# One plan of eight shared PSUM banks, an unrolled order of work and no spare products, in an eight-core vision-and-text layer

**Trace summary.** One profiled execution on the slowest core, in us unless ns is written; L12 is line 12 of the kernel. 1 busy time (PEld: TensorE's weight loads), 2 busy tenths in 40 slices (PEclk: granted clock), 3 DMA queues, 4 the chain that ended last, 5 costly groups with the idle time before them and its releaser, 6 DMA issues.

```text
span 586.2 us, 13679 instructions; the slowest of 8 cores (578.8 to 586.2 us)
## 1 busy us (share of the span) xinstructions
PE 498.2 (85%) x4912; PEld 317.3 (54%) x4912; DVE 362.9 (62%) x1263; ACT 372.9 (64%) x1460; POOL 129.5 (22%) x208
## 2 busy tenths in 40 slices
PE   2448167998999999999999999998999799978966
PEld 2346123634464667566756575666565546544656
DVE  5343187645796579757984798488647853861160
ACT  1003067676677886988698769875987697864212
POOL 3258489230015001500150015001200200020020
PEclk9775655779897999999999999997999799989978
DMA  6412130113101220131013101110111000000000
GB/s 155 143 50 58 30 103 6 33 34 91 45 3 31 80 60 3 37 97 53 4 34 101 51 3 42 49 50 3 38 57 46 16 4 18 14 18 11 20 15 15
DMA packets 34141, 25.21 MB, mean 43 GB/s; under 512 B 6481, under 2 KB 32346, under 8 KB 34074
## 3 DMA queue, kind: packets, MB, share of 16 engines
q1 hardware_dynamic: 33130, 23.50, 13.8%
q10 hardware_dynamic: 944, 0.84, 0.6%
HBM read 10.57 MB, written 2.81 MB: 23 GB/s over the span
## 4 chain that ended last, share of the span: by engine, by line
PE 48%; ACT 20%; DVE 11%; DMA 6%; SPq 6%; POOL 5%; issue 4%; ACTq 0%; DVEq 0%; POOLq 0%
ACT G L1091 10%; PE score L691 8%; PE sums_bank L706 8%; PE work L856 6%; PE work L880 5%; PE sums_bank L716 5%; PE work L804 4%; ACT score L1091 4%; ACT PL L1091 4%; PE work L895 3%; POOL out_sb L566 2%; SPq L456 2%; PE work L915 2%; DMA q_stack<-log_rest 2%; DVE y_sb L1456 2%
## 5 line engine op out<-in xcount | busy, mean ns | idle before, releaser
L1091 ACT ACTIVATE score<-score,neg_r 128x274 f32<-128x274 f32 x216 | 100.3, 468 | 87.0 <-DVE neg_r L1245 85.8
L1245 DVE TENSOR_REDUCE neg_r<-score 128x1 f32<-128x274 f32 x216 | 85.9, 436 | 65.7 <-PE score L691 61.3
L1091 ACT ACTIVATE G<-score,neg_c 128x274 f32<-128x274 f32 x216 | 103.2, 497 | 24.9 <-DVE neg_c L1245 24.9
L691 PE MATMUL score<-k_stack,q_stack 96*128 96x274 bf16 (+1 forms) x384 | 93.3, 307 | 16.8 <-DMA k_stack<-qk_parts 7.4
L1245 DVE TENSOR_REDUCE neg_c<-score 128x1 f32<-128x274 f32 x216 | 83.9, 434 | 29.8 <-PE score L691 28.2
L1091 ACT ACTIVATE PL<-score 128x274 f32<-128x274 f32 x216 | 83.2, 433 | 24.4 <-PE score L691 24.3
L591 POOL TENSOR_TENSOR rstd_b<-mv_b,minus_half 128x3 f32<-128x3 f32 x8 | 7.0, 880 | 314.2 <-DVE mv_b L1400 314.2
L691 PEld LDWEIGHTS score<-k_stack,q_stack 96*128 96x128 bf16 (+1 forms) x384 | 32.8, 101 | 65.4 <-issue 16.5
L895 PE MATMUL work<-tok_w_sb,x_sb 128*128 128x192 f32 (+1 forms) x192 | 42.1, 380 | 16.4 <-DVE row_pad L1236 10.7
L1091 ACT ACTIVATION_READ_ACCUMULATOR PL<-score 128x1 f32 x216 | 52.5, 243 | 0.0
L691 PE MATMUL score<-q_stack,k_stack 99*128 99x274 bf16 x192 | 45.9, 301 | 6.1 <-DMA q_stack<-log_rest 2.8
(11 more groups left out here) (187 smaller groups left out, 916.8 us busy)
## 6 DMA issues: line engine op xcount, KB each, us to landing
x_sb<-in_x SPq DMA_DIRECT2D x7, 588.0 KB, 4.8
q_stack<-qk_parts SPq DMA_DIRECT2D x48, 72.0 KB, 2.7
k_stack<-qk_parts SPq DMA_DIRECT2D x48, 72.0 KB, 2.7
a_spread<-a_rows_dram SPq DMA_DIRECT2D x32, 68.5 KB
k_stack<-qk_parts SPq DMA_DIRECT2D x48, 36.0 KB, 2.1
q_stack<-qk_parts SPq DMA_DIRECT2D x48, 36.0 KB, 2.1
out_tokens<-out_sb SPq DMA_DIRECT2D x8, 192.0 KB
a_rows_dram<-a_row SPq DMA_DIRECT2D x8, 137.0 KB, 2.2
```

The costliest lines, as they stand in the source:

```text
L691: last = nc.tensor.matmul(score[ring][:, 0:S], still[:, h, P * c:P * c + P], move[:, h, 0:S], start=True, stop=True)
L1091: nc.scalar.activation(dst, score[ring][:, 0:S], ACT.Exp, accum_out=total[:, col:col + 1], **bias).then_inc(score_free[ring], 1)
L1245: nc.vector.tensor_reduce((neg_r, neg_c)[phase][:, col:col + 1], tile[:, 0:S], op=ALU.max, axis=AX_X, negate=True).then_inc(max_ready[phas ...
```

**Old kernel.**

- median of 3 runs: 586.33 us
- lowest: 586.07 us
- span of the profiled execution (core 7, the slowest): 586.2 us
- spans of the 8 cores: 578.8 to 586.2 us
- TensorE busy: 498.2 us (85%)
- ScalarE busy: 372.9 us (64%)
- VectorE busy: 362.9 us (62%)
- GpSimd busy: 129.5 us (22%)
- products of the identity, 112 instructions: 22.0 us busy
- mean granted clock of TensorE, core 7: 0.897
- TensorE waiting for the logs, 190 to 470 us: 7.0 us, 5 times
- TensorE waiting for score banks, 190 to 470 us: 0.9 us for FIRST tiles and 0.2 us for COLUMNS

**Task.**

```python
patches = patchify(x)                       # 196 patches of 768 values an image
h = concat([cls, patches @ W + b, txt])     # 274 tokens of 192
hn = layernorm(h)
q, k, v = heads(hn @ Wq + bq), heads(hn @ Wk + bk), heads(hn @ Wv + bv)   # 12 heads of 16
scores = q @ k.T / sqrt(16)
u = v_ = 0
for _ in range(3):                          # Sinkhorn in the log domain
    u  = log_mu - logsumexp(scores + u + v_, axis=-1) + u
    v_ = log_mu - logsumexp(scores + u + v_, axis=-2) + v_
ctx = exp(scores + u + v_) * s @ v
y = layernorm(ctx @ Wo + bo + hn)
h2 = h + (ln_g * y + ln_b)
out = h2 + ffn(layernorm(h2))               # up to 768, tanh gelu, down to 192,
                                            # weights scaled by mixed coefficients
```

**Change tried.** The table of passes is replaced by a written-out order for 8 images on every engine, the same order but for the starts and ends. All eight PSUM banks are one pool; every job, the turned sums (T4, T5, T6) and the sums (H4, H5, H6) too, is given a bank. TensorE no longer waits for the constants of GpSimd and VectorE before its first product. The spare products are gone. For image 0 ScalarE's queue issues the copies of the keys. GpSimd's scaling of the feed-forward weights is cut into pieces, and the third block of image 0 is split after the first of them.

```diff
-RING = 4
+ROW_STEP = P + 1
+BANKS = 8
...
-        score = [ctx.enter_context(nc.psum_tensor(f"score{r}", [P, 512], F32)) for r in range(RING)]
-        work = [ctx.enter_context(nc.psum_tensor(f"work{r}", [P, 512], F32)) for r in range(NBANK)]
-        sums_bank = ctx.enter_context(nc.psum_tensor("sums_bank", [P, 512], F32))
+        psum = [ctx.enter_context(nc.psum_tensor(f"bank{r}", [P, 512], F32)) for r in range(BANKS)]
...
+            def take(job, image, bank, *inputs):
+
+                before = banks.take(job, image, bank)
+                uses = dict(sorted(banks.place[name, image] for name in inputs))
+                if uses.get(bank, -1) + 1 < before:
+                    uses[bank] = before - 1
+                for other, n in uses.items():
+                    if n >= 0:
+                        pe.wait_ge(bank_free[other], n + 1)
+                return psum[bank]
...
+            scores(3, FIRST, 20, 6, 2)
+            h5(2, 0, 1)
+            scores(3, FIRST, 22, 5, 4, 3, 7)
+            h5(2, 1)
...
-            def spare_product(image):
-
-                if live(image):
-                    nc.tensor.matmul(sums_bank[:, SPARE:SPARE + P], ident[:], ident[:], start=True,
-                                     stop=True)
...
-            pe.wait_ge(pool_prep, POOL_FIRST)
-            pe.wait_ge(vector_prep, VECTOR_PREPS)
-            for it in schedule.passes:
-                one_pass(it)
...
+            def stack_keys(b):
+
+                act.wait_ge(vector_prep, VECTOR_PREPS)
+                stack_part(act, 0, b, *places[b][0])
...
+            split_hn(0, 0)
+            split_hn(0, 1)
+            stack_keys(1)
+            stack_keys(2)
+            exps(0, FIRST, 0, 6)
+            split_hn(1, 0)
+            split_hn(1, 1)
...
             constants()
-            for it in schedule.passes:
-                one_pass(it)
...
+            residuals(1)
+            mix_factors()
+            clear_factors()
+            add_factors(0, 0, 0)
+            split_left(0, 2)
+            split_left(1, 0)
+            split_left(1, 1)
+            rstd("f", mv_f, rstd_f, 2)
+            residuals(2)
+            add_factors(0, 0, 1)
+            add_factors(0, 0, 2)
+            scale_up(0, 0)
...
+            scale_up(1, wide)
+            split_up()
+            scale_down()
+            split_left(1, 2)
```

More of the change, by code:

```diff
@@ L71, in column_of, with __init__, take @@
     return 2 * H + g if h is None else c * H + h
[L74 to L107, removed]
+class Banks:
+    def __init__(self):
+        self.uses = [0] * BANKS
+        self.place = {}
+    def take(self, job, image, bank):
+        before = self.uses[bank]
+        self.place[job, image] = (bank, before)
+        self.uses[bank] += 1
+        return before
 def early_fusion_kernel(nc, x, txt, tok_w, tok_b, cls, wqk, wv, wo, bqk, bv, bo, ln_g, ln_b,
@@ L112, in early_fusion_kernel @@
     B = x.shape[0]
-    schedule = Schedule(B)
+    assert B == 8, B
+    banks = Banks()
     with ExitStack() as ctx:
@@ L243, in early_fusion_kernel @@
         front_low = sem("front_low")
[L245 to L248, removed]
+        bank_full = [sem(f"bank_full{r}") for r in range(BANKS)]
+        bank_free = [sem(f"bank_free{r}") for r in range(BANKS)]
         var_ready = {s: sem(f"var_ready_{s}") for s in "fbc"}
@@ L290, in flat, with held, full, free @@
             return t.rearrange("p h b m -> p h (b m)")
-        def live(n):
-            return 0 <= n < B
         def spread(t, rows, n):
             return t[0:rows, :].unsqueeze(1).to_broadcast([rows, n, E])
[L300 to L309, removed]
-        def freed(job, image):
[L313 to L319, removed]
+        def held(job, image):
+            return psum[banks.place[job, image][0]]
+        def full(job, image):
+            bank, before = banks.place[job, image]
+            return bank_full[bank], before + 1
+        def freed(job, image):
+            return bank_free[banks.place[job, image][0]]
+        def free(job, image):
+            bank, before = banks.place[job, image]
+            return bank_free[bank], before + 1
         def g_tile(image, k):
@@ L327, in tile_name @@
             return f"S{phase}_{k}"
[L329 to L338, removed]
-        block = ctx.enter_context(nc.Block())
+        q_heads, k_heads = slice(PER_BLOCK, H), slice(0, H - PER_BLOCK)
@@ new lines, in early_fusion_kernel, with stack_part @@
+        places = (
+            ((q_stack, Q_BLOCKS, slice(0, PER_BLOCK), slice(0, P)),),
+            ((k_stack, K_BLOCKS, k_heads, slice(P // 2, P)),
+             (q_stack, Q_BLOCKS, q_heads, slice(0, P // 2))),
+            ((k_stack, K_BLOCKS, slice(H - PER_BLOCK, H), slice(0, P)),),
+        )
+        def stack_part(engine, n, b, stack, parts, heads, rows):
+            engine.wait_ge(parts_ready, BLOCKS * n + b + 1)
+            first = heads.start == 0
+            for i, part in enumerate(parts):
+                engine.dma_start(stack[D * i:D * i + D, n % 2, heads, :],
+                                 qk_parts[rows, part, b, :])\
+                    .then_inc(stacked_first if first else stacked_rest, 16)
@@ L399, in store_out @@
             def store_out(n):
-                if not live(n):
-                    return
-                wait_read(sp, n, "O_0", "O_1", "O_2")
+                for i in range(3):
+                    sp.wait_ge(*free(f"O_{i}", n))
                 sp.dma_start(out[n, 0:2 * P, :].rearrange("(c p) e -> p c e", p=P),
@@ L444, in stack_parts @@
                 if n < 2:
                     sp.wait_ge(vector_prep, VECTOR_PREPS)
[L447 to L458, removed]
@@ new lines, in stack_block @@
+                for part in places[b][1:] if n == 0 and b > 0 else places[b]:
+                    stack_part(sp, n, b, *part)
+            load_x(0)
+            load_txt(0)
+            load_x(1)
+            load_txt(1)
+            stack_block(0, 0)
+            stack_block(0, 1)
+            load_x(2)
+            load_txt(2)
+            stack_block(1, 0)
+            stack_block(1, 1)
+            load_x(3)
+            load_txt(3)
+            store_logs("L", 0, 0, q_stack, L_ROW)
+            stack_block(1, 2)
@@ L1079, in exp_tile @@
                         reader, g = divmod(last_in_slot, GROUPS)
-                        bank, before = schedule.job["C_0" if 4 * g < NEAR else "C_1", reader]
-                        act.wait_ge(work_full[bank], before + 1)
+                        act.wait_ge(*full("C_0" if 4 * g < NEAR else "C_1", reader))
                 if phase == PLAN and image > 0 and k == 0:
-                    act.wait_ge(half_done, 3 * image)
+                    act.wait_ge(*full("H6", image - 1))
+                bank = psum[banks.place[job, image][0]]
@@ L1084, in exp_tile @@
                 if phase == PLAN:
-                    wait_scores(act, phase, image, k)
+                    act.wait_ge(*full(job, image))
                 else:
                     act.wait_ge(max_ready[phase], TILES * image + k + 1)
-                neg, total, dst = ((neg_r, rho, score[ring][:, 0:S]), (neg_c, kappa, g_tile(image, k)),
+                neg, total, dst = ((neg_r, rho, bank[:, 0:S]), (neg_c, kappa, g_tile(image, k)),
                                    (None, sigma, PL[:, k, :]))[phase]
@@ L1090, in exp_tile, with exps @@
                 bias = {} if neg is None else {"bias": neg[:, col:col + 1]}
-                nc.scalar.activation(dst, score[ring][:, 0:S], ACT.Exp, accum_out=total[:, col:col + 1],
-                                     **bias).then_inc(score_free[ring], 1)
+                nc.scalar.activation(dst, bank[:, 0:S], ACT.Exp, accum_out=total[:, col:col + 1],
+                                     **bias).then_inc(freed(job, image), 1)
+            def exps(image, phase, lo, hi):
+                for k in range(lo, hi):
+                    exp_tile(image, phase, k)
@@ new lines, in _ @@
+            a_rows(1)
+            gelu(0, 0)
+            gelu(0, 1)
+            gelu(0, 2)
+            gelu(0, 3)
+            gelu(0, 4)
+            gelu(0, 5)
+            load_exp_table()
+            exps(3, FIRST, 0, 5)
+            copy_sums(1, 2)
+            exps(2, COLUMNS, 0, 10)
+            exps(3, FIRST, 5, 6)
+            exps(2, COLUMNS, 10, 12)
+            split_hn(4, 0)
+            exps(2, COLUMNS, 12, 27)
+            log_sums(2, 1)
+            split_hn(4, 1)
+            exps(3, FIRST, 6, 9)
@@ new lines, in _ @@
+            split_high("X_1", 2, h2T_part[0][:, 1, :], h2T_high)
+            exps(3, PLAN, 20, 27)
+            exps(4, FIRST, 9, 16)
+            copy_sums(3, 0)
+            exps(4, FIRST, 16, 27)
+            log_sums(4, 0)
+            a_rows(3)
+            gelu(2, 0)
+            gelu(2, 1)
+            gelu(2, 2)
+            gelu(2, 3)
+            gelu(2, 4)
+            gelu(2, 5)
+            load_exp_table()
+            exps(5, FIRST, 0, 5)
+            copy_sums(3, 2)
```

(357 more changed lines are left out.)

1917 lines of the change are left out of this document (1255 added, 662 removed).

**Predicted.** From the third image on TensorE was taken to set the pace, at about 58 us an image. The sum was 586.3 - 3 + 6 - 6 + 3, about 587 us, no change, range 574 to 601 us.

**After the run.** Change in run time: +1.6%.

The changed kernel took 596.25 us (median; 593.8 to 598.26) against 586.97 us for the kernel before beside it. The ratio is 1.0162, with a 95% interval of 1.0122 to 1.0202: slower, by 9 us, with the whole interval above 1 and its end at about 2%. Every ratio here leaves out executions in which the cores of one die ran at a lower clock than the others (two of four with the new start alone, one of five without the spare products), so it can differ from the quotient of the medians.

What follows compares the result with a forecast made beforehand.

Steps and rivals of the forecast that it cites:

- the best case: Whole kernel: deeper banks and unblocked start both pay in full, no clock drop is added, and it ends near 573 us.
- the cost of the start: Start, images 0 and 1: postponed weight scaling makes image 0's column logs leave 3 to 6 us later, +3 us net.
- hidden by products done ahead: Image 0's column logs: products done ahead hide part of their leaving 3 to 6 us later, leaving +3 us.
- the first product could start early and gain nothing: Start: first product ready earlier, but the second image's load still goes out near 17.9 us, behind the weights: no gain.
- The waits for the logs: TensorE before transposing the column logs: without five of seven spare products the 0.73 us wait grows to about 1.8 us.
- the even chance: Twelve-product block behind the column-log wait: half a chance that four more images fall in clock, some 3 us each.
- The price of leaving out the spare products: TensorE, steady images: -3 us for products saved and +6 us for clock drops behind longer column-log waits.
- -3 us for the products: Two of seven spare products lie where TensorE is bound: 0.4 us an image saved, -3 us in all.
- +6 us for added clock drops: Behind the column-log wait: four more images slowed would be +12 us; at half a chance, +6 us.
- the forecast of -6 us: Eight shared banks let TensorE run further ahead of ScalarE through the plan tiles: -1 us an image, -6 us.

**Why the prediction held in its range and missed in its sum.**

The prediction was 587 us, no change, with a range of 574 to 601 us. (Its terms add up to 586.3 us. The 573 us that it names for the best case is not reached by its terms alone: they give 577 us, and the start has no figure there.) The kernel took 596.25 us, inside the range and within 2%, but it is slower by 1.6%, where no change was expected. The step that failed is the cost of the start, put at 3 us. Undoing the two changes of the start took the kernel from 1.0162 of the time before to 0.9987, about 10 us (an estimate from the two ratios, taken in different batches).

**The main cause of the loss is one wait in ScalarE's queue at the start.** For image 0 the change puts the copies of the keys into ScalarE's queue, ahead of its first exponentials. The third block of keys is given out by GpSimd only at about 51 us, so ScalarE's first exponential starts at 55.14 us instead of 44.41 us (profiled cores). What follows is late against the changed kernel with this block's keys put back on SyncE's queue: the third image's first product (55.87 us against 48.14 us), GpSimd's long weight scaling behind the splits of image 1 (71.46 us against 65.19 us), and the column logs of image 0 (114.57 us against 108.75 us). With only that one block's keys put back the kernel stood at 1.0025 of the time before, instead of 1.0162. With both changes of the start put into the kernel before, and nothing else, it stood at 1.0159, from two executions. With both undone in the changed kernel it stood at 0.9987. The time at which TensorE turns the column logs of image 1 (median over the cores) moved with it: 163.6 us before, 171.5 us after, 163.8 us with the one block back.

A rule that bears on this is in the Trainium skill, DMA: Bandwidth & Descriptors, section Anatomy of one DMA — SWDGE (gpsimd) path: "any semaphore wait happens on the issuing sequencer before dispatch". The section follows a DMA issued from GpSimd; the traces here agree for ScalarE's queue: 12 copies span 17.68 us of it when the last six must wait for GpSimd, and 6 copies span 4.08 us when they need not.

**The start was mis-sized: the wait in ScalarE's queue had no term.** The prediction said that the moved scaling would begin 5 to 8 us earlier, that the column logs would leave 3 to 6 us later, and that this would cost 3 us net. The scaling began 7.7 us earlier (71.46 us against 79.14 us) and the logs left 3.2 us later by the two profiled cores, 114.57 us against 111.39 us, or 5 us by the medians over the cores. These numbers came true by luck, as the reason was not the one given. With the scaling moved and nothing else, it began 13.8 us earlier, at 65.33 us, the logs left at 108.55 us, 2.8 us earlier than before, and the kernel was at 1.0021. The standing ScalarE took back 6 of these 13.8 us.

**Nothing was hidden by products done ahead.** The score tiles that need the logs began 5.4 us later by the medians over the cores, 117.3 us against 111.9 us, and one image later the delay was 7.9 us, not 3 us. The prediction put no price on the clock in this stretch. From 120 to 135 us TensorE ran at a granted clock of 0.61 to 0.83 (median of the eight cores 0.64), where before it had 0.77 to 1.00 (median 1.00). That this is what made 5.4 us into 7.9 us is likely, but no run separates it.

**That the first product could start early and gain nothing was right.** It started at 8.73 us instead of 10.69 us, but the second image's first product started at 26.64 us against 26.41 us: the load of that image is issued behind the weights.

**The waits for the logs grew as said, and the clock dropped about as often as the even chance had it.** In images 1 to 4, 0.73 us became 1.77 to 1.79 us on every core; the forecast was about 1.8 us. The block of twelve products behind it was slow in 15 of 24 cases of images 2 to 4, 2.8 to 3.8 us instead of 2.11 us. The loss on this block is at most 1.7 us, and what the drops cost beyond it was not measured; the forecast was some 3 us for each. In images 5 to 7 the waits grew by 1.3 to 1.7 us, for which the sum had no term. Nor did TensorE set the pace everywhere before: of the 5 us from 455 to 460 us, at the wait of image 6, it was busy 2.37 us, so it was not busy over 90% in every window from 190 to 500 us, as the description of the profile has it.

**The price of leaving out the spare products was right in sign, too small, and put in the wrong place.** The prediction gave -3 us for the products and +6 us for added clock drops, +3 us together. Left out alone, they cost 1.0% (1.0046 to 1.0157), about 6 us, and 4.2 us of that shows between images 1 and 7. The reason given, a clock drop behind a longer wait for the column logs, is not what that kernel shows: that wait was only 0.95 us, and the block behind it was slow in none of 24 cases. The drop that its trace shows came behind a wait for the row logs, 1.31 us long, after many small waits. This is one place; what the other microseconds are stays open.

**The shared banks: the forecast of -6 us fits, but was not shown by itself.** The changed kernel with the old start has no spare products and yet stands at 0.9987, while the kernel before without spare products stands at 1.0101. Between these two lie the shared banks, the layout by hand and the earlier first product. They make up for about 1.1%, some 6 us. Which of them does it was not tried alone; the earlier first product gains nothing at the second image, which leaves the banks as the likeliest, argued and not shown. If so, a loss of some 6 us and a gain of the same size cancel in the changed kernel with the old start.

The cost of the moved scaling by itself also stays open. Alone it gave 1.0021 with an interval that holds 1. In the changed kernel with all keys back on SyncE's queue, undoing it as well took the ratio from 1.0047 (1.0011 to 1.0083) to 0.9987 (0.9950 to 1.0025), and these two intervals overlap.

**What to carry to other kernels.**

Before a transfer is moved to another engine's queue to share the issuing, look at what it waits for, and what of that engine's own work stands behind it: the wait moves with it. Here 4 us of issuing in an idle engine did not delay its first exponential, and a wait for a late producer in the same queue cost over 1%. A delay at the start of a pipelined kernel need not be hidden by what runs ahead. Here 5.4 us had become 7.9 us one image later, so its price is read from a mark several stages on, not from the delay itself.

**What the runs showed that was not expected.**

- Products whose results nothing reads were worth 1.0% (ratio 1.0101 without them). Without them TensorE had more small waits; in the one place looked at, a wait of 1.31 us in a stretch with 3.69 of 5 us busy was followed by a clock of 0.66 in the next 5 us.
- With eight shared banks there are fewer small waits for ScalarE (on core 4 from 190 to 470 us 1.6 us in 9 places, against 4.7 us in 25 with the ring of four), and the wait before the column logs is longer (1.78 us against 0.95 us), both without spare products.
- The total of busy time misleads here: TensorE was busy 488.8 us after and 498.2 us before, and the kernel was slower. Of the time before, 22.0 us were spare products, so the rest of TensorE's work was busy 476.2 us before, less than after.
